# Attention scores from two fp32r parts in 49 rows instead of six bf16 products in 99, with two heads in the two halves of the array

### What does this kernel compute?

```python
xr = conv_general_dilated(x, sr_w, stride 2)            # 28 x 28 = 784 keys an image
x_kv = layernorm(xr) * ln_g + ln_b
q = (x_q @ Wq)                                          # 8 heads of 16
k, v = x_kv @ Wkv
attn = jnp.einsum('bhnd,bhmd->bhnm', q, k) * scale
bias = pos_emb[REL[..., 0], REL[..., 1]][:, :Nk]        # 3136 x 784, shared by heads and images
attn = jax.nn.softmax(attn + bias, axis=-1)
out = jnp.einsum('bhnm,bhmd->bhnd', attn, v)
x = x + out @ proj_w + proj_b
x = x + ffn(layernorm(x))                               # 2 of 8 experts a token
```

### What does the change do?

q and k are split into two fp32r parts instead of three bf16 parts, so ScalarE's copy to a middle part and VectorE's second subtraction go. Three products of parts and one shift row make 49 rows. Even heads lie in partitions 0 to 48 and odd heads in 64 to 112, so the score matmuls of a pair's two heads use different halves of the array's rows and different PSUM banks. The two bias matmuls of each head now come after both score matmuls of their pair. PE's program for attention becomes a loop of two laps, each with the 14 tiles of two images written out. Loads of q for a tile are 8 DMAs instead of 7, those of k for an image 6 as before, with half as many and twice as long rows. The branch for a non-zero shift is changed likewise.

```diff
-PARTS = 6
-QPART = (0, 0, 1, 1, 0, 2)
-KPART = (0, 1, 0, 1, 2, 0)
-KROWS = PARTS * HD
-SHIFT = 3
+PARTS = 3
+QPART = (0, 0, 1)
+KPART = (0, 1, 0)
+PROW = (0, HD, 2 * HD + 1)
+SROW = 2 * HD
+KROWS = PARTS * HD + 1
+HALF = 64
+HPT = H // 2
...
-        qp = sb(early, "qp", [C, 3, U, QT], BF16)
-        r1 = sb(early, "r1", [C, U, QT], F32)
+        qp = sb(early, "qp", [C, 2, U, QT], F32R)
...
-        kst = [sb(mid, f"kst{s}", [128, H, NK], BF16) for s in range(2)]
+        kst = [sb(mid, f"kst{s}", [128, HPT, NK], F32R) for s in range(2)]
-        qst = sb(mid, "qst", [128, NQ, H, QT], BF16)
+        qst = sb(mid, "qst", [128, NQ, HPT, QT], F32R)
...
+            def load_k(s, at, done):
+                for i, part in enumerate(KPART):
+                    for e in range(2):
+                        src = k_parts[part, :, bass.ds(at, NK)].rearrange("(j e d) n -> e d j n", e=2, d=HD)
+                        row = HALF * e + PROW[i]
+                        sp.dma_start(kst[s][row:row + HD].bitcast(F32), src[e]).then_inc(done, 16)
...
 (ScalarE, token stage)
-                for u in range(U):
-                    act.wait_ge(r1_done, U * i + u + 1 + U)
-                    nc.scalar.activation(qp[:, 1, u], r1[:, u], ACT.Copy).then_inc(qm_done, 1)
...
 (VectorE, token stage)
-                    dve.wait_ge(qm_done, U * i + u + 1)
-                    nc.vector.scalar_tensor_tensor(r1[:, u], ps[:, 4 + u, 0:QT], HD ** -0.5, qp[:, 0, u],
-                                                   ALU.mult, ALU.subtract).then_inc(r1_done, 1)
+                    nc.vector.scalar_tensor_tensor(qp[:, 1, u], ps[:, 4 + u, 0:QT], HD ** -0.5, qp[:, 0, u].bitcast(F32),
+                                                   ALU.mult, ALU.subtract).then_inc(ql_done, 1)
...
-                for u in range(U):
-                    dve.wait_ge(qm_done, U * i + u + 1 + U)
-                    nc.vector.tensor_tensor(qp[:, 2, u], r1[:, u], qp[:, 1, u], ALU.subtract).then_inc(ql_done, 1)
...
 (PE, attention)
+                    pair = 2 * g + hp
                     for e in range(2):
-                        h = GRP * g + 2 * hp + e
-                        to = ps[0:KC, BANKS[slot] + e, 0:QT]
-                        mm = nc.tensor.matmul(to, kst[b % 2][0:KROWS + SHIFT, h, r * KC:(r + 1) * KC],
-                                              qst[0:KROWS + SHIFT, bass.ds(qt, 1), h, :], start=True, stop=p not in ON_PE)
-                        if p in ON_PE:
+                        rows_e = slice(HALF * e, HALF * e + KROWS)
+                        mm = nc.tensor.matmul(ps[0:KC, BANKS[slot] + e, 0:QT], kst[b][rows_e, pair, r * KC:(r + 1) * KC],
+                                              qst[rows_e, qt, pair, :], start=True, stop=p not in ON_PE)
+                    if p in ON_PE:
+                        for e in range(2):
+                            to = ps[0:KC, BANKS[slot] + e, 0:QT]
                             nc.tensor.matmul(to, ident_r[:], bias_rows(qt, r, bias_r), start=False, stop=False)
                             mm = nc.tensor.matmul(to, ident_r[:], bias_rows(qt, r, bias_l), start=False, stop=True)
...
-            for b in range(B):
-                pe.wait_ge(kv_in[b % 2], 16 * (PARTS + 1) * (b // 2 + 1))
-                attend(b * NQ, 0, b, b - 1 if b else None)
-                with pe.Fori(1, NQ) as qt:
-                    attend(qt + b * NQ, qt, b, b)
-            for q in range(CPT - LAG, CPT):
-                values(NT - 1, B - 1, q)
+            with pe.Fori(0, B // 2) as lap:
+                for b in range(2):
+                    pe.wait_ge(kv_in[b], 16 * (2 * PARTS + 1) * (lap + 1))
+                    for qt in range(NQ):
+                        n = (2 * lap + b) * NQ + qt
+                        pe.wait_ge(q_ready, n + 1)
+                        for q in range(CPT):
+                            scores(n, qt, b, q)
+                            if q >= LAG:
+                                values(n, b, q - LAG, b == 0 and qt == 0)
+                            elif b or qt:
+                                values(n - 1, b if qt else b - 1, CPT + q - LAG)
+                for q in range(CPT - LAG, CPT):
+                    values(2 * NQ * (lap + 1) - 1, 1, q)
```

More of the change, by code:

```diff
@@ L88, in metaformer_kernel @@
     pos_of = dram("pos_of", (FEAT, POSN, FEAT), F32)
-    q_parts = dram("q_parts", (3, C, TOK), BF16)
-    k_parts = dram("k_parts", (3, C, B * NK), BF16)
+    q_parts = dram("q_parts", (2, C, TOK), F32)
+    k_parts = dram("k_parts", (2, C, B * NK), F32)
     v_dram = dram("v_dram", (B, KC, NC * H * VW), F32)
-    shift = dram("shift", (SHIFT, H, TOK), BF16)
+    shift = dram("shift", (H, TOK), F32)
     o_dram = dram("o_dram", (NG, C, TOK), F32)
@@ L174, in metaformer_kernel @@
         xn = sb(early, "xn", [C, U, QT], F32)
-        qp = sb(early, "qp", [C, 3, U, QT], BF16)
-        r1 = sb(early, "r1", [C, U, QT], F32)
+        qp = sb(early, "qp", [C, 2, U, QT], F32R)
         xkv = sb(early, "xkv", [C, B * NK], F32)
         v_sb = sb(early, "v_sb", [KC, NC, H, VW], F32)
-        zero_bf = sb(early, "zero_bf", [SHIFT * H * TOK // N, N], BF16)
+        zeros = sb(early, "zeros", [H * TOK // N, N], F32)
         xg = xt[:].rearrange("p u n -> p (u n)")
@@ L199, in metaformer_kernel @@
         g_max = sb(mid, "g_max", [1, 2 * QT], F32)
-        g_rest = sb(mid, "g_rest", [1, 2 * QT], F32)
-        g_part = sb(mid, "g_part", [1, SHIFT, 2 * QT], BF16)
+        g_part = sb(mid, "g_part", [1, 2 * QT], F32R)
         mid.close()
@@ L236, in metaformer_kernel @@
         ln_done, rs_done, xn_done, q_done = sem("ln_done"), sem("rs_done"), sem("xn_done"), sem("q_done")
-        conv_done, qh_done, r1_done, qm_done = sem("conv_done"), sem("qh_done"), sem("r1_done"), sem("qm_done")
+        conv_done, qh_done = sem("conv_done"), sem("qh_done")
         ql_done, xkv_done, q_out = sem("ql_done"), sem("xkv_done"), sem("q_out")
@@ L240, in metaformer_kernel @@
         kxm_done, kxn_done, kxg_done = sem("kxm_done"), sem("kxn_done"), sem("kxg_done")
-        v_done, kr1_done, km_done, vcopy_done, v_set = sem("v_done"), sem("kr1_done"), sem("km_done"), sem("vcopy_done"), sem("v_set")
+        v_done, vcopy_done, v_set = sem("v_done"), sem("vcopy_done"), sem("v_set")
         k_out = [sem(f"k_out{u}") for u in range(2)]
@@ L248, in metaformer_kernel @@
         g_bias, g_top_done, g_max_done, g_part_done = sem("g_bias"), sem("g_top_done"), sem("g_max_done"), sem("g_part_done")
-        g_out, g_step, g_rest_done = sem("g_out"), sem("g_step"), sem("g_rest_done")
+        g_out, g_step = sem("g_out"), sem("g_step")
         kv_in = [sem(f"kv_in{s}") for s in range(2)]
@@ L368, in _ @@
             sp.wait_ge(shift_set, 1)
-            sp.dma_start(shift.rearrange("s h t -> (s h t)").rearrange("(p n) -> p n", n=N), zero_bf[:]).then_inc(shift_out, 16)
+            sp.dma_start(shift.rearrange("h t -> (h t)").rearrange("(p n) -> p n", n=N), zeros[:]).then_inc(shift_out, 16)
             with nc.allow_non_contiguous_dma(reason="the biases, by partition"):
@@ L379, in _ @@
                 for u in range(U):
-                    sp.wait_ge(ql_done, U * i + u + 1)
-                    for part in range(3):
-                        sp.dma_start(q_parts[part, :, bass.ds((U * i + u) * QT, QT)], qp[:, part, u, :]).then_inc(qp_out[u], 16)
+                    sp.wait_ge(ql_done, U * i + u + 1 + U)
+                    for part in range(2):
+                        sp.dma_start(q_parts[part, :, bass.ds((U * i + u) * QT, QT)], qp[:, part, u, :].bitcast(F32)).then_inc(qp_out[u], 16)
             with sp.Fori(0, B) as b:
                 for u in range(2):
-                    sp.wait_ge(ql_done, NT + 2 * b + u + 1)
-                    for part in range(3):
-                        sp.dma_start(k_parts[part, :, bass.ds(b * NK + u * KT, KT)], qp[:, part, u, 0:KT]).then_inc(k_out[u], 16)
+                    sp.wait_ge(ql_done, NT + 2 * b + u + 1 + U)
+                    for part in range(2):
+                        sp.dma_start(k_parts[part, :, bass.ds(b * NK + u * KT, KT)], qp[:, part, u, 0:KT].bitcast(F32)).then_inc(k_out[u], 16)
                 sp.wait_ge(vcopy_done, 2 * b + 2)
@@ L391, in _, with load_q @@
             for u in range(U):
-                sp.wait_ge(qp_out[u], 48 * NT // U)
+                sp.wait_ge(qp_out[u], 32 * NT // U)
             for u in range(2):
-                sp.wait_ge(k_out[u], 48 * B)
+                sp.wait_ge(k_out[u], 32 * B)
             sp.wait_ge(v_out, 16 * B)
             sp.wait_ge(shift_out, 16)
-            sp.wait_ge(ones_set, 2)
+            sp.wait_ge(ones_set, 4)
             sp.wait_ge(pool_step, 3)
             fill(rows[E * REGION:E * REGION + SPARE * BLK, :], SUBS * E, SUBS * SPARE, dummy_out)
+            def load_k(s, at, done):
[4 more added lines that the diff above has]
+                        sp.dma_start(kst[s][row:row + HD].bitcast(F32), src[e]).then_inc(done, 16)
```

(102 more changed lines are left out.)

1 line of the change is left out of this document (removed).

### What does the profiler show before the change?

The page is one execution under the profiler, slowest core; times in us unless marked ns, Lnnn a source line. Parts: engine busy times, 40 slices in busy tenths (PEclk is TensorE's granted clock), DMA queues, the critical chain, the costliest instruction groups (busy, mean ns, idle before and its releaser), DMA issues. The chain is left out here.

```text
span 2072.7 us, 34872 instructions
## 1 busy us (share of the span) xinstructions
PE 1574.3 (76%) x9028; PEld 952.7 (46%) x9028; DVE 1307.6 (63%) x2095; ACT 1198.8 (58%) x1752; POOL 567.1 (27%) x596
## 2 busy tenths in 40 slices
PE   0776429999999999999998155554449999997556
PEld 0444213333333333333333133333349999997556
DVE  0344528888888888888887245545538888886333
ACT  0555318888898888888888011221228888885000
POOL 1222110000000000000000046666655777777000
PEclk9998759999999999999999555555559999999666
DMA  3422377222322242210000655555455555553555
GB/s 71 135 95 91 109 106 120 47 41 45 66 44 41 40 72 41 45 36 23 13 18 18 184 140 148 146 157 158 126 113 184 193 186 188 194 186 118 169 168 159
DMA packets 178748, 219.49 MB, mean 106 GB/s; under 512 B 37523, under 2 KB 156211, under 8 KB 178595
## 3 DMA queue, kind: packets, MB, share of 16 engines
q1 hardware_dynamic: 156915, 172.39, 32.9%
q0 software_dynamic: 17760, 40.17, 5.9%
q10 hardware_dynamic: 4032, 6.42, 1.0%
HBM read 108.42 MB, written 73.61 MB: 88 GB/s over the span
## 5 line engine op out<-in xcount | busy, mean ns | idle before, releaser
L934 DVE TENSOR_TENSOR sbias<-ps,bias 112x896 f32<-112x896 f32 x672 | 683.6, 1083 | 189.9 <-PE ps L1259 97.7
L743 ACT ACTIVATE prob<-sbias 112x896 f32<-112x896 f32 x672 | 627.4, 950 | 148.9 <-DVE sbias L934 103.6
L1259 PE MATMUL ps<-qst,kst 99*112 (+1 forms) x1568 | 406.0, 367 | 71.9 <-SPq L442 36.5
L1273 PE MATMUL ps<-prob,vst 112*32 112x448 f32 x3136 | 376.3, 552 | 1.2 <-ACT prob L743 1.2
L1259 PEld LDWEIGHTS ps<-qst,kst 99*112 99x112 bf16 x1568 | 172.2, 129 | 426.1 <-DVE sbias L934 193.6
L646 POOL DMA_INDIRECT y_dram<-yv,xb x219 | 253.9, 1160 | 122.1 <-issue 69.8
L635 POOL DMA_INDIRECT rows<-rw,idx x224 | 219.9, 982 | 152.7 <-issue 118.1
L617 POOL DMA_DIRECT2D o_dram<-ob x56 | 30.5, 544 | 841.2 <-ACT ob L729 841.2
L1304 PE MATMUL ps<-on,pw_sb 128*128 128x448 f32 x112 | 93.8, 993 | 154.5 <-DVE on L980 154.5
L1358 PE MATMUL ps<-x_r,w1c 128*128 128x384 f32 x584 | 168.3, 349 | 0.0
L1368 PE MATMUL ps<-h_r,w2c 128*128 128x384 f32 x584 | 167.9, 348 | 0.5 <-ACT yc L805 0.5
(11 more groups left out here) (186 smaller groups left out, 1950.0 us busy)
## 6 DMA issues: line engine op xcount, KB each, us to landing
w1c<-w1p SPq DMA_DIRECT2D x73, 512.0 KB
qst<-q_parts SPq DMA_DIRECT2D x168, 112.0 KB
xb<-rows SPq DMA_DIRECT2D x73, 193.5 KB, 2.8
o_dram<-ob POOLq DMA_DIRECT2D x56, 224.0 KB, 2.2
on<-o_dram SPq DMA_DIRECT2D x28, 448.0 KB
bc<-r_dram SPq DMA_DIRECT2D x56, 224.0 KB
yt<-y_dram SPq DMA_DIRECT2D x28, 448.0 KB, 4.0
q_parts<-qp SPq DMA_DIRECT2D x84, 112.0 KB, 1.7
```

The source lines that it names most:

```text
L743: nc.scalar.activation(prob[:, q % PSLOTS, 2 * hp:2 * hp + 2, :], src, ACT.Exp).then_inc(exp_done, 1)
L934: nc.vector.tensor_tensor(sbias[:, slot], ps[0:KC, BANKS[slot]:BANKS[slot] + 2, 0:QT], bias_rows(qt, r).unsqueeze(1).broadcast_to([KC, 2, ...
L1259: mm = nc.tensor.matmul(to, kst[b % 2][0:KROWS + SHIFT, h, r * KC:(r + 1) * KC], qst[0:KROWS + SHIFT, bass.ds(qt, 1), h, :], start=True, s ...
L1273: mm = nc.tensor.matmul(ps[j * VW:(j + 1) * VW, 4 + g, 0:QT], vst[b % 2][:, r, GRP * g + j, :], prob[:, q % PSLOTS, j, :], start=(r == 0), ...
```

### What were the times without the change?

| what | us |
|---|---|
| median of 3 runs (2074.76 to 2080.93) | 2079.92 |
| the profiled execution's own time | 2074.32 |
| its span in the profile | 2072.7 |
| PE busy | 1574.3 (76%) |
| VectorE busy | 1307.6 (63%) |
| ScalarE busy | 1198.8 (58%) |
| GpSimd busy | 567.1 (27%) |

### What happened to the run time?

New time over old: 1.0133, so slower.

The changed kernel takes 2105.77 us (median of 4 runs, 2102.73 to 2109.26) against 2078.83 us of before on the same chip: a ratio of 1.0133, 95% interval 1.011 to 1.0155. It is 27 us slower. A median in this document takes all executions of a kernel; a ratio leaves out those more than 1.5% above the kernel's fastest, which ran at a lower granted clock.

What follows compares the result with a forecast made beforehand. The tensor engine was taken to set attention's pace before, ScalarE after the change. Savings of 67 us in attention, 17 token stage, 6 key laps and 3 first loads sum to 93, so 1987, stated as 1990 us, range 1966 to 2028.

Steps and rivals of the forecast that it cites:

- The tensor engine gets faster when two heads run side by side: In attention: overlap cuts a plain step's scores from 0.89 us to 0.45 to 0.67, so 22.1 to 25.2 us a tile.
- ScalarE takes over ... I put a tile at 27.2: In attention: ScalarE, at 26.2 us plus short waits, sets a tile of 27.2; 2.4 x 28 = 67 us less.
- Unrolling takes away the 1.30: At each attention tile's start: the idle 1.30 us belongs to the loop boundary and goes when the loop is unrolled.
- the way to slower: In attention: thinner tensor stream loses its clock, 25 us a tile become 50; a sixth costs 115 us, 2100; slower 0.05.
- a full gain of 93: Whole kernel: sum of 67 us in attention, 17 token stage, 6 key laps and 3 first loads.
- The seven laps of the token stage, put at 17 less: Token stage: without ScalarE's second copy and VectorE's last subtraction, the next mean subtraction starts 2.4 us sooner, seven times.
- The key laps and the small work behind them, put at 6 less: Key stage: the four key laps lose the same two operations as the token stage, an estimated 6 us.
- the wait for the first loads, put at 3 less: First loads: the same bytes come in runs twice as long, an estimated 3 us less.

### Why was the prediction wrong?

The forecast was 1990 us in a range of 1966 to 2028; it was 2105.8, and on the other side of the 2078.8 of before. The main cause: the change took tensor work away that was hardly on the path, and with the idle that it left the clock fell to half for about 183 of 833 us of attention (mean granted 0.89; 1.00 before, in the steady 805 us). That lengthened a tile from 29.5 us at full clock to 31.5 on average, 31.8 with the two tiles around a jump. With the same kernel refilled by useless repeats of the scores in six of a tile's 14 steps, the mean clock was 0.98, tiles took 29.49 us, and the kernel 2071 us.

**The tensor engine gets faster when two heads run side by side: right.** It was put at 22.1 to 25.2 us a tile. The trace gives 0.59 us for four scores where it was 0.89, and 14 x (0.59 + 0.89) + 4 x 0.99 = 24.7. With all scores doubled, eight take 1.00, so two further heads side by side cost 0.205 us, about what one took before (0.89 / 4 = 0.22 with its share of the entry): the overlap is nearly full, and what stays is about 0.18 us of 0.59 that four scores cost beyond it. The Trainium skill, "TensorEngine Tiling (Array Packing)", Key Properties, says that different tiles of the array work in parallel, and that changing the tiling mode drains it. The 0.205 us agree with the first and the 0.18 with the second, though no run separates a drain from other costs of the change from values to scores.

**"ScalarE takes over ... I put a tile at 27.2": this step failed first.** The tile was to shrink with the tensor work until ScalarE, at 26.2 us and a little waiting, would set it. At full clock the changed kernel's tile is 29.5 us, 0.4 below before, not 2.4 below. The tensor engine was busy 57.4 of 60 us before, but what set the tile was a chain through one of the three slots, in program order. VectorE's add frees a slot; then come the scores of the pair with the bias (606.92 in the trace after), its four bias matmuls (607.31), the values of an earlier step (608.30) and the next scores (609.19), which reach VectorE at 609.78. That is 2.86 us, in which VectorE has two adds to do, so it idles 0.92. In the trace before the same chain ran from 606.92 to 609.97, 3.05 us, and VectorE idled 1.0 to 1.1. Only a third of the chain is scores, and the tile's start has an idle of its own (below). A busy share of 96% did not mean that the tile shrinks with the tensor work. With half of the bias matmuls left out in those pairs, in the kernel refilled by repeats, the idle fell to 0.68 and the tile from 29.49 to 28.57, in one profiled execution.

**"Unrolling takes away the 1.30": wrong.** The idle at a tile's start was taken for the loop's. It is the slot order: 28 pairs over three slots make the last pair of a tile and the first of the next share one. With only the tensor program of the old kernel written out, tiles stayed at 29.87 us and the kernel took 11 us more, 2092.0 against 2081.4; its two tiles around the jump back took 10.7 us more than two others. With the changed kernel's last pair in another slot the idle went, full-clock tiles took 28.48 us, and the kernel took 2063.6 us (2051.4 to 2093.1), against 2105.8 with the slot shared. The trace before already pointed there: the 1.30 us ended with an add of VectorE.

**The clock: named as the way to slower, priced at 2100 us, and slower given 5 in 100.** The mechanism was right and the chance was too low. The stream now pauses at slot waits, longest at a tile's start (1.58 us), and the half clock returned in nearly every tile. The pause is not all of it: with the last pair in another slot it was gone, and 16 of 27 tiles kept the full clock, but the others did not. That 2100 lies near 2105.8 is luck: it was 115 us for a sixth of the tiles wholly at half clock, on top of a full gain of 93. Measured were 51 us, spread over nearly all tiles, and a gain of 35. The price of a microsecond at half clock is about a third of one (tiles of 33.8 us with 13.3 us at half clock, of 29.47 with 0.4), as the tensor engine is not all of the path. The Trainium skill, "TensorE: Matmul & The Clock Gate", in its section on PSUM-queue depth-cycling, tells of such a kernel: banks are cycled, the engine idles briefly between groups of matmuls, and the clock swings between its two levels. The trace agrees: one such swing has 1.00 until 621.5 us, 0.50 to 628.3 and 1.00 again to 651.5.

**Token and key stages and first loads, 26 us: the sum was nearly right, by luck.** VectorE's first add in attention starts at 274.4 us and not 297.4, so 23 us. The seven laps of the token stage, put at 17 less, gave 7.8: the key stage's first subtraction starts at 184.17 and not 191.94. In a lap the next mean subtraction does follow VectorE's last maximum closely, but a lap takes 19.3 us on average and not 20.7, so only 1.4 of the 2.4 us a lap came back over the first six. The key laps and the small work behind them, put at 6 less, gave 13; the wait for the first loads, put at 3 less, went from 36.90 to 34.73 us. The two traces, before and then after:

```profile
191.94 1.03 DVE L855 TENSOR_TENSOR xm<-xkv,ps 128x392 f32<-128x392 f32 x2
260.40 0.14 DVE L894 TENSOR_SCALAR flag<-s 1x1 int32<-1x1 f32 x1
297.44 3.09 DVE L934 TENSOR_TENSOR sbias<-ps,bias 112x896 f32<-112x896 f32 x3 [36.90 <-PE ps L1259]
```

```profile
89.60 0.61 DVE L844 TENSOR_REDUCE q_max<-qp 128x448 f32 x1
90.38 2.88 DVE L839 TENSOR_TENSOR xm<-xt,ps 128x448 f32<-128x448 f32 x4 [0.17 <-PE ps L1185]
...
184.17 1.22 DVE L850 TENSOR_TENSOR xm<-xkv,ps 128x392 f32<-128x392 f32 x2 [1.12 <-PE ps L1201]
239.58 0.14 DVE L886 TENSOR_SCALAR flag<-s 1x1 int32<-1x1 f32 x1
274.45 2.09 DVE L920 TENSOR_TENSOR sbias<-ps,bias 112x896 f32<-112x896 f32 x2 [34.73 <-PE ps L1246]
```

The sum over the two profiled executions, 34.9 us apart: -23 in front, -12 by the full-clock tile, +51 by the clock, +11 around the jump, +7 at the end of attention and behind it. The last is unexplained.

### What carries over to other kernels?

Before shortening the busiest engine, follow one slot of the ring around: what frees it, what stands in program order in between, and how long the next engine idles; the work taken away counts only as far as it lies in that chain. Then ask what the freed engine does with its spare time: in a stream with waits in every tile, a lighter tensor engine can lose its full clock and give back more than it won. An idle that recurs once a tile belongs to the ring's order as readily as to the loop, and its releaser says which.

### What did the runs show of the hardware?

- Repeating matmuls for nothing made a kernel faster: scores issued twice in six steps of a tile brought 2105.8 us to 2071.2, with a mean granted clock in attention of 0.98 and not 0.89. Repeated in all 14 steps they brought the clock back too, but the kernel to 2124.2 us, as the tensor engine was the limit again.
- One backward jump in a long written-out tensor program (14 tiles a lap) cost 10 to 20 us over the seven kernels that have it, counted as the two tiles around it against two ordinary ones at full clock. Of that, 3.1 to 3.4 us are a wait of the tensor engine that no semaphore explains; the rest comes with the drained pipeline and the half clock around it, and no run separates these two. The kernel with loops of one tile showed no such wait: its tiles are 29.87 us, the same as in the written-out code.
- Two fp32r score matmuls of 49 rows in the two halves of the array together cost 0.205 us for 448 columns at full clock, (1.00 - 0.59) / 2. One bf16 matmul of 99 rows cost 0.22 with its share of the entry (0.89 / 4).
